# A two-stage graph network on one core: one-hots made tile by tile, 17-column edge sums, bf16 edge products, later state and row steps, and an earlier load for the first layer

## The diff under test

- One-hots: a `tensor_tensor` over three, four or thirteen tiles becomes one `tensor_scalar` per tile, against an f16 row of indices with the key as an f32 scalar. This holds for the ranks, the counts' source side, the slots, and the gathered rows and edge attributes of the layers. The rows of indices of the sort (98, 132 and 516 columns) are laid out in pieces with gaps.
- Edge attributes: the three bf16 parts are summed before the turn (17 columns in place of 51), the sums are stored as three bf16 parts, and in layers 1 and 2 their product with the weights is two bf16 matmuls of 115 and 51 rows in place of one f32 matmul of 51 rows. Copying the attributes beside the gathered rows in layer 0 moves from VectorE to ScalarE.
- In layers 1 and 2 a block's row sums are turned by a transpose into a bank of their own, and VectorE adds that bank in a second add; layer 0 keeps the f32 matmul into the group's bank.
- In the slots, "new" comes three slots after "gates" (it was one), "row" one after it, and the group's steps two slots later; tanh is written to PSUM, and some waits change with it.
- The loads of layer 0's features and first count matrices are issued behind the last dense stores of the slots; group 0 of layer 0 does all its dense products and then its gathered rows. ScalarE issues the last group's stores.

The diff, cut to its core:

```diff
-                    steps += [(base + 1 + k, s, x.n0 + i) for k, s in enumerate(("sum", "turn", "gates", "new", "row"))]
+                    steps += [(base + k, s, x.n0 + i) for k, s in ((1, "sum"), (2, "turn"), (3, "gates"), (6, "new"), (7, "row"))]
...
-        steps += [(base + 6 + k, s, x.g) for k, s in enumerate(("dev", "norm", "high", "rest", "mid", "low"))]
+        steps += [(base + 8 + k, s, x.g) for k, s in enumerate(("dev", "norm", "high", "rest", "mid", "low"))]
...
-        KEY = [big(40).bitcast(F16) for _ in range(2)]
+        KEY = [big(80) for _ in range(2)]
...
-            key = KEY[w.q % 2][:, GT * i:GT * i + GT]
-            v.tensor_tensor(OH[g % 3][:, :, :], key.unsqueeze(2).broadcast_to([P, GT, NB]),
-                            IOTM[:, :].unsqueeze(1).broadcast_to([P, GT, NB]), ALU.is_equal).then_inc(*hot.inc())
+            for c in range(GT):
+                at = GT * i + c
+                got = v.tensor_scalar(OH[g % 3][:, c, :], IOTM[:, :, 0:NB // 7], KEY[w.q % 2][:, at:at + 1], None, ALU.is_equal)
+            got.then_inc(*hot.inc())
...
-            rel = RECS[k % 2][:, par, x.at:x.at + x.n, 1]
-            v.tensor_tensor(OHS[m % 3][:, 0:x.n, :], rel.unsqueeze(2).broadcast_to([P, x.n, P]),
-                            IOTA[:, :].unsqueeze(1).broadcast_to([P, x.n, P]), ALU.is_equal).then_inc(*ohs.inc())
+            for i in range(x.n):
+                got = v.tensor_scalar(OHS[m % 3][:, i, :], I132[:, :, 0:44], RECS[k % 2][:, par, x.at + i, 1:2], None, ALU.is_equal)
+            got.then_inc(*ohs.inc())
             for i in range(x.n):
                 c = x.c0 + i
                 if c >= 8:
                     v.wait_ge(mt.sem, c - 7)
-                v.tensor_scalar(OHD[c % 8], I512[:], DSF[k % 2][:, par, x.at + i:x.at + i + 1], None,
+                v.tensor_scalar(OHD[c % 8], I516[:, :, 0:172], DSF[k % 2][:, par, x.at + i:x.at + i + 1], None,
...
-            d, e = DD[:, s2, 0:P], DD[:, s2, P:2 * P]
+            d, gb = DD[:, s2, 0:P], PS[6 + s2]
+            less, more, new = gb[:, 0:P], gb[:, 256:384], gb[:, 384:512]
...
-                v.tensor_tensor(d, XB[:, n % 4, :], TN[:, s2, :], ALU.subtract).then_inc(*dve.inc())
-                v.tensor_tensor(e, XB[:, n % 4, :], TN[:, s2, :], ALU.add).then_inc(*dve.inc())
+                v.tensor_tensor(less, XB[:, n % 4, :], new, ALU.subtract).then_inc(*dve.inc())
+                v.tensor_tensor(more, XB[:, n % 4, :], new, ALU.add).then_inc(*dve.inc())
                 v.wait_ge(dve.sem, dve.total)
-                v.tensor_tensor(d, d, RZ[:, s2, P:2 * P], ALU.mult).then_inc(*xb_free.inc())
+                v.tensor_tensor(d, less, RZ[:, s2, P:2 * P], ALU.mult).then_inc(*xb_free.inc())
                 v.wait_ge(xb_free.sem, n + 1)
-                v.tensor_tensor(y, d, e, ALU.add).then_inc(*y_done.inc())
+                v.tensor_tensor(y, d, more, ALU.add).then_inc(*y_done.inc())
...
-            v.tensor_tensor(hot[:, 0:n, :], IO256[:, :].unsqueeze(1).broadcast_to([P, n, 256]),
-                            DREL[:, GT * q:GT * q + n].unsqueeze(2).broadcast_to([P, n, 256]), ALU.is_equal).then_inc(*q0_hot.inc())
+            for i in range(n):
+                got = v.tensor_scalar(hot[:, i, :], IO256[:, :], DREL[:, GT * q + i:GT * q + i + 1], None, ALU.is_equal)
+            got.then_inc(*q0_hot.inc())
...
-                v.tensor_copy(GL[:, r % LR, :, 3 * P:XC], EAP[:, x.k % 2, BD + LT * g:BD + LT * g + LT, :, :].rearrange(
-                    "p c r k -> p c (r k)")).then_inc(*row_attr.inc())
-            v.tensor_tensor(SL[:, r % LR, :, :], RELA[:, LT * q:LT * q + LT].unsqueeze(2).broadcast_to([P, LT, P]),
-                            IOTA[:, :].unsqueeze(1).broadcast_to([P, LT, P]), ALU.is_equal).then_inc(*row_hot.inc())
+            for i in range(LT):
+                got = v.tensor_scalar(SL[:, r % LR, i, :], IOTH[:, :], RELA[:, LT * q + i:LT * q + i + 1], None, ALU.is_equal)
+            got.then_inc(*row_hot.inc())
...
-            v.tensor_tensor(OHL[:, n % 2, :, :],
-                            RECL[:, x.k % 2, 0:BD, 1].rearrange("p (j c) -> p j c", c=4)[:, :, n - x.block0].unsqueeze(2).broadcast_to([P, J, P]),
-                            IOTA[:, :].unsqueeze(1).broadcast_to([P, J, P]), ALU.is_equal).then_inc(*ohl.inc())
+            for j in range(J):
+                got = v.tensor_scalar(OHL[:, n % 2, j, :], IOTH[:, :], RECL[:, x.k % 2, 4 * j + n - x.block0, 1:2], None, ALU.is_equal)
+            got.then_inc(*ohl.inc())
...
-                v.tensor_copy(ROW[:, n % 2, P:P + 51], bank[:, 3 * P:XC]).then_inc(*attr_red.inc())
+                v.tensor_reduce(ROW[:, n % 2, P:P + 17], bank[:, 3 * P:XC].rearrange("p (r k) -> p k r", r=3), X,
+                                ALU.add).then_inc(*dve.inc())
...
-                v.tensor_tensor(AGS[:, 0:wb], HTI[:, before % 2, 0:wb], PS[before % 2][:, 0:wb], ALU.add).then_inc(*agg_done.inc())
+                dense = v.tensor_tensor(AGS[:, 0:wb], HTI[:, before % 2, 0:wb], PS[before % 2][:, 0:wb], ALU.add)
+                if before < SG:
+                    dense.then_inc(*agg_done.inc())
+                    return
+                dense.then_inc(*dve.inc())
+                v.wait_ge(dve.sem, dve.total)
+                v.wait_ge(turned.sem, GRP[before].block0 + GRP[before].nb)
+                v.tensor_tensor(AGS[:, 0:wb], AGS[:, 0:wb], PS[2][:, 0:wb], ALU.add).then_inc(*agg_done.inc())
+
+            def attr_rest():
+                v.wait_ge(t17_done.sem, 2 * (before + 1))
+                if before:
+                    v.wait_ge(tp_mid.sem, before)
+                v.tensor_tensor(TR[:, 0:wb], T17[:, before % 2, 0:wb], TP[:, before % 2, 0, 0:wb], ALU.subtract).then_inc(*tp_rest.inc())
+
+            def attr_low():
+                v.wait_ge(tp_mid.sem, before + 1)
+                v.tensor_tensor(TP[:, before % 2, 2, 0:wb], TR[:, 0:wb], TP[:, before % 2, 1, 0:wb], ALU.subtract).then_inc(*tp_rest.inc())
...
-                if n >= 2:
-                    s.wait_ge(y_done.sem, n - 1)
                 s.activation(RZ[:, s2, :], PS[6 + s2][:, 0:256], ACT.Sigmoid).then_inc(*rz_done.inc())
             if step == "new":
                 s.wait_ge(n_in.sem, n + 1)
-                s.activation(TN[:, s2, :], DD[:, s2, 0:P], ACT.Tanh).then_inc(*tanh_done.inc())
+                s.activation(PS[6 + s2][:, 384:512], DD[:, s2, 0:P], ACT.Tanh).then_inc(*tanh_done.inc())
...
+        attrs_so_far = [0]
+
+        def row_attrs_scalar(s, upto):
+            while attrs_so_far[0] < min(upto, QL):
+                r = attrs_so_far[0]
+                x = group_of(r)
+                at = BD + LT * (r - x.group0)
+                s.wait_ge(ea3.sem, x.k + 1)
+                if r >= LR:
+                    s.wait_ge(row_sum.sem, r - LR + 1)
+                s.copy(GL[:, r % LR, :, 3 * P:XC], EAP[:, x.k % 2, at:at + LT, :, :].rearrange("p c r k -> p c (r k)")).then_inc(*row_attr.inc())
+                attrs_so_far[0] += 1
...
-                    t.wait_ge(n_in.sem, n - 1)
+                    t.wait_ge(y_done.sem, n - 1)
...
-            if x.lay == 0:
-                t.wait_ge(attr_red.sem, n + 1)
-                if c == 0 and x.k:
-                    t.wait_ge(t51_done.sem, x.k)
-                t.matmul(PS[2][0:51, P * c:P * (c + 1)], ROW[:, n % 2, P:P + 51], IDN[:], start=True,
-                         stop=True).then_inc(*attr_all.inc())
             t.wait_ge(row_red.sem, n + 1)
+            if x.lay:
+                if c == 0 and x.k == SG:
+                    t.wait_ge(t17_done.sem, 2 * SG)
+                elif c == 0:
+                    t.wait_ge(agg_done.sem, x.k)
+                t.transpose(PS[2][:, P * c:P * (c + 1)], ROW[:, n % 2, 0:P], IDN[:]).then_inc(*turned.inc())
+                return
+            if c == 0 and x.k:
+                t.wait_ge(t17_done.sem, 2 * x.k - 1)
+            t.transpose(PS[2][0:17, P * c:P * (c + 1)], ROW[:, n % 2, P:P + 17], IDN[:]).then_inc(*attr_all.inc())
...
-                        got = t.matmul(PS[4 + i][:, 0:wb], MM[:, lb, P * i:P * (i + 1)], T51[:, before % 2, 0:wb], start=False, stop=True)
+                        t.matmul(PS[4 + i][:, 0:wb], MMH[:, lb - 1, cols], TL[:, before % 2, 0:wb], start=False, stop=False)
+                        got = t.matmul(PS[4 + i][:, 0:wb], MML[:, lb - 1, cols], TL[0:51, before % 2, 0:wb], start=False, stop=True)
...
-                    if d // MB < x.groups:
+                    if k and d // MB < x.groups:
...
+                if k and (d - 2) % (MB * KQ) == 0 and 1 <= (d - 2) // (MB * KQ) <= x.nb:
                     turn_tensor(t, x, (d - 2) // (MB * KQ) - 1)
+            if k == 0:
+                for g in range(x.groups):
+                    rows_tensor(t, x, g)
+                    if g % KQ == 0 and g:
+                        turn_tensor(t, x, g // KQ - 1)
+                turn_tensor(t, x, x.nb - 1)
...
+                if ("low", SG - 2) in steps:
```

(84 more changed lines are left out.)

142 lines of the change are left out of this document (78 added, 64 removed).

## What the kernel has to compute

```python
def gated(x, src, dst, typ):                      # L0
    msg = x[src] @ W_msg.T + b_msg + embed[typ]
    m = segment_sum(msg, dst, N)                  # only nodes < 12500
    r, z, n = GRU gates of (m @ W_ih.T + b_ih, x @ W_hh.T + b_hh)
    return (1 - z) * n + z * x

def gin(h, concat, p):                            # one layer of L1; a self loop at every node
    ee = edge_attr @ enc_w + enc_b
    e = concatenate([h[ei[1]], ee], 1) if concat else h[ei[1]] + ee
    a = segment_sum(e, ei[0], N)
    return relu(bn(a @ w1 + b1)) @ w2 + b2

x = layernorm(x + gated(x, src, dst, typ))
h = relu(gin(x, False, p0)); h = relu(gin(h, True, p1)); h = gin(h, True, p2)
out = layernorm(x + h)
```

## The kernel as it stood

| | |
|---|---|
| time, median of 3 | 9196.6 us (9154.8 to 9212.3) |
| the profiled execution's own time, and its span | 9196.1 us, 9192.3 us |
| PE, DVE, POOL, ACT busy | 6132.8, 3250.8, 4998.5, 1366.7 us |
| granted TensorE clock, mean | 0.805 |

### Its profile

One profiled execution on the slowest core, in us unless ns is written; L12 is line 12 of the kernel. 1 busy time (PEld: TensorE's weight loads), 2 busy tenths in 40 slices (PEclk: granted clock), 3 DMA queues, 4 the chain that ended last, 5 costly groups with the idle time before them and its releaser, 6 DMA issues.

```text
span 9192.3 us, 82317 instructions
## 1 busy us (share of the span) xinstructions
PE 6132.8 (67%) x28969; PEld 2906.4 (32%) x29103; DVE 3250.8 (35%) x8077; ACT 1366.7 (15%) x2496; POOL 4998.5 (54%) x4958
## 2 busy tenths in 40 slices
PE   3445454554645433545556998989888888889888
PEld 1112121221212212323323444444444333444443
DVE  6434353443434333645555433333111111122222
ACT  1123132222322210111111111110000000000000
POOL 5553534435354455555554766666665555666664
PEclk5677676776767766766667999999999998999999
DMA  5356574755757552222225777767666666766665
GB/s 197 85 127 160 118 175 109 174 138 137 169 124 166 134 138 68 78 82 76 78 78 153 218 215 208 219 204 235 198 199 190 195 196 207 213 198 199 206 197 174
DMA packets 1388002, 1479.03 MB, mean 161 GB/s; under 512 B 818595, under 2 KB 1125604, under 8 KB 1387596
## 3 DMA queue, kind: packets, MB, share of 16 engines
q1 hardware_dynamic: 1175100, 1124.63, 43.0%
q0 software_dynamic: 212496, 349.08, 15.1%
HBM read 1024.47 MB, written 281.76 MB: 142 GB/s over the span
## 4 chain that ended last, share of the span: by engine, by line
PE 45%; another core or an unknown queue 32%; issue 10%; DVE 8%; DMA 2%; ACT 2%; POOL 1%; SPq 0%; ACTq 0%; DVEq 0%; POOLq 0%
PE ps L2618 20%; PE ps L2409 7%; PE ps L2588 4%; PE ps L2395 2%; PE ps L2554 1%; PE ps L2469 1%; DVE BIG L1984 1%; PE ps L2556 1%; PE ps L2470 1%; DMA BIG<-MT 1%; PE ps L2541 1%; PE ps L2508 1%; POOL rec_q L2661 1%; ACT MT L2209 1%
## 5 line engine op out<-in xcount | busy, mean ns | idle before, releaser
L2694 POOL DMA_INDIRECT GL<-h_gathered,IDXA x2646 | 2683.7, 1014 | 1611.5 <-issue 698.0
L2618 PE MATMUL ps<-MS,HP 128*128 128x512 bf16 (+1 forms) x11700 | 2844.7, 387 | 60.5 <-issue 39.5
L2661 POOL DMA_INDIRECT rec_q<-BIG x1563 | 1527.2, 977 | 1882.3 <-DVE BIG L1812 1387.6
L2409 PE MATMUL ps<-MT,XPS 128*128 128x512 bf16 x3780 | 1137.7, 413 | 1217.7 <-issue 730.9
L2618 PEld LDWEIGHTS ps<-MS,HP 128*128 128x128 bf16 x11700 | 1162.5, 101 | 1397.0 <-issue 329.9
L2676 POOL DMA_INDIRECT BIG<-x_parts,SRCq x739 | 782.8, 1059 | 647.5 <-PE ps L2508 403.6
L2209 ACT CAST MT<-ps 128x512 bf16<-128x512 f32 x1274 | 737.2, 587 | 2364.2 <-remote 1271.9
L2409 PEld LDWEIGHTS ps<-MT,XPS 128*128 128x128 bf16 x3822 | 374.4, 102 | 1748.2 <-issue 885.4
L2061 DVE TENSOR_REDUCE ROW<-ps 128x128 f32<-128x384 f32 x294 | 163.0, 555 | 1924.1 <-PE ps L2588 1043.7
L1861 DVE CAST CAR<-ps 128x98 f16<-128x98 f32 x429 | 109.9, 256 | 1853.3 <-remote 1335.9
L2588 PE MATMUL ps<-GL,SL 128*128 128x384 bf16 (+1 forms) x2646 | 607.5, 339 | 33.4 <-DVE SL L2027 26.2
(11 more groups left out here) (209 smaller groups left out, 5013.5 us busy)
## 6 DMA issues: line engine op xcount, KB each, us to landing
MS<-counts SPq DMA_DIRECT2D x936, 512.0 KB
counts<-BIG SPq DMA_DIRECT2D x312, 512.0 KB
XPS<-x_parts SPq DMA_DIRECT2D x168, 384.0 KB
GL<-h_gathered,IDXA POOLq DMA_INDIRECT x2646
rec_q<-BIG POOLq DMA_INDIRECT x1563
rec_q<-BIG SPq DMA_DIRECT2D x44, 490.0 KB, 10.4
HTI<-h_cols SPq DMA_DIRECT2D x72, 256.0 KB
RECL<-rec_q SPq DMA_DIRECT2D x24, 520.0 KB
```

Of the source, the lines that this page charges most:

```text
L2409: got = t.matmul(PS[6 + x.j % 2][:, :], XPS[:, x.load % 3, i, part, :], MT[:, m % 3, 512 * i:512 * (i + 1)], start=4 * x.u + i + part == 0 ...
L2618: got = t.matmul(bank[:, 0:w].rearrange("p (b c) -> p b c", c=P), HP[:, d, part, :], MS[:, i % MR, 0:x.nb, d % MB, :], start=d + part == 0 ...
L2661: g.indirect_dma_start(out=RAd, out_offset=bass.IndirectOffsetOnAxis(ap=POSI[:, c:c + 1], axis=0), in_=RECA[q % 3][:, c - a, :], in_offset ...
L2694: g.indirect_dma_start(out=GL[:, r % LR, i, 0:3 * P], out_offset=None, in_=HGd[lay], in_offset=bass.IndirectOffsetOnAxis(ap=IDXA[:, a + i: ...
```

## Timing with the edit

New time over old: 1.0037, so close to no change.

The changed kernel takes 9212.2 us (median of 29 runs, 9176.1 to 9235.1); the kernel before took 9176.9 us in the same set (29 runs, 9138.8 to 9237.4). The ratio is 1.0037, 95% interval 1.0024 to 1.0049: about 35 us, or 0.4%, slower, where 8700 us were forecast. The profiled execution of the changed kernel took 9244.1 us, longer than any of the 29, so the stages of the two traces differ by 50 us in sum and not by 35.

The account below looks back on a forecast made before the run. No engine was held to be full; time goes in waits between engines working in order. Gains of 250 (slots), 130 (layers 1 and 2), 50 (layer 0), 40 (crossing) and 30 (sort) sum to 500 us: 8700 us, between 8450 and 9020.

Parts of the forecast that it names:

- the crossing: The stretch from the slots to layer 0: forecast to gain 40 us.
- 30 us, perhaps nothing: Sort: gain from cheaper one-hots, held to be off the path because VectorE idles 1853 us after ranks.
- The slots of the gated unit, -250 us: Slots stage, 3450 to 4900 us: a gain of 250 us, from less one-hot work and a shorter sigmoid wait.
- The 479.8 us wait for the sigmoid: Slots: VectorE's idle time before the state step, forecast nearly to vanish with "new" two slots later.
- the gathers' 1003 us: Slots: 783 us busy plus 220 us of issue, the length below which the stage cannot go.
- a possible 400: Slots: the possible gain in us, with a floor of 1003 of about 1450 us; 250 of it was taken.
- Layers 1 and 2, -130: Layers 1 and 2, TensorE 87% busy: 130 us gained from a cheaper edge-sum product and cheaper turns.
- layer 0 -50: Layer 0: 50 us gained from shorter attribute turns and less VectorE work.
- The product with the edge sums: Layers 1 and 2: 116 us in f32 becomes four bf16 matmuls a group, about 0.24 us each, 48 us.
- The turns: Layers 1 and 2: 96 us become transposes at 0.15 us each, 30 us.
- the waits for the reduced row: Layers 1 and 2: 329 us, left as they are because nothing makes the reduction start earlier.
- The rival: Small `tensor_scalar` near 0.25 us at any width: sort grows some 300 us, slots gain 100, about 9300 us; slower 0.06.

## Afterwards

### Why the prediction was wrong

The forecast was 8700 us, with a chance of 0.87 for faster by over 1% and 0.07 for a time within 1%, which is what came: 9212.2 us against 9176.9, a ratio of 1.0037 (1.0024 to 1.0049), clear of 1 on the slow side. The sum promised -500 us; the two traces give sort +118, slots with the crossing +33, layers -101, together +50. The largest miss is the slots', where 290 us were promised with the crossing and nothing came, because the gathers that GpSimd issues hold the other engines. That the kernel became slower at all has another cause, in the sort.

**Main cause of the loss: the gapped row of indices in the sort.** The counts' target one-hot, one `tensor_scalar` per tile of 128 edges, reads its 512 indices (516 with padding) as three pieces of 172 with gaps. It takes 524.0/1274 = 0.41 us of VectorE each, against 0.29 us for the contiguous row, 152 us more over the sort. With this row alone contiguous again, and every other new one-hot kept, the sort took 3383 us against 3491 to 3504 with the gaps on the same chip, and the kernel's ratio to the one before became 0.9942 (0.9906 to 0.9978), so that it was faster than the one before, by 0.6% and not by the 5% forecast. Putting all three one-hots back gave the same sort, 3386 us, and the kernel before has 3389 there. The other new one-hots add 135 us of VectorE work and cost nothing.

**The sort, "30 us, perhaps nothing" because VectorE idles 1853 us after the ranks.** Two errors. I took the new one-hots for cheaper, and they are dearer: 0.19 us for 98 columns (0.14 per tile before), 0.21 for 132 (0.17), 0.41 for 516 (0.29). And I took idle time summed over the stage for slack in every part of it. Most of the idle time lies in the bursts of 64 scatters, some 82 us each, in which VectorE is 17 to 18% busy. In the quiet stretches of some 64 us between them it was 67% busy before and is 79% busy now. The last 20 of them take 69.2 us on average in place of 64.0, and 60.2 with the contiguous row; the bursts did not grow. That the gapped row passes what VectorE had free there is argued from these numbers, and was not tried in steps.

**The slots of the gated unit, -250 us.** This is the step that failed most. VectorE's work fell, though by 140 us (789 to 649) where some 220 were expected: a 256-column one-hot costs 0.22 us and not 0.16. The 479.8 us wait for the sigmoid vanished. The end was not as forecast: 1530 us became 1563. What failed is the overlap. The prediction took the gathers' 1003 us for a floor beside which the other engines work, and so 250 us of a possible 400 as free to gain. The runs show that they hold the rest. With one gather per slot in place of four the changed stage took 869 us in place of 1564, that is 1.25 us less for each gather left out, the full time between two gathers; with all gathers but a sixth of the bytes 1553 us; the kernel before with one gather per slot 1019 us. So the change saves 150 us of the engines' own work (one run of each), and this comes out only where the gathers are few. The waits only moved: as the sigmoid's went, TensorE's wait for ScalarE's copy of the turned sums rose from 356.8 to 478.2 us. With the steps put back to their old slots the sigmoid wait was 739.6 us and the stage 1579 us: a wait of that size was worth 15 to 45 us. By what the gathers hold the engines (their number, the rows that they fetch, or the long rows in which they are issued) stays open.

**Layers 1 and 2, -130, with layer 0 -50 and the crossing -40.** Right in direction: the three layers gained 101 us between the traces, and on the experiments' chip 132 us (4175 us with the old layers, 4043 with the new, one run each). The layers' two sizes were off. The product with the edge sums fell from 116 to 79 us and not to 48, since a bf16 matmul of 512 columns takes 0.40 us there and not 0.24; no row stood behind the 0.24, and it is near what such matmuls cost in the long rows of the dense products (2786.9/11232 = 0.25 us). The turns fell from 96 to 64 us and not to 30, since one transpose between other work takes 0.33 us; the 0.15 us came from transposes four in a row. That the waits for the reduced row stay was nearly right, 329 to 288 us. The crossing shows no gain either: from the last gather of the slots to the first dense product it took 101 us before and 100 us after.

**The rival, a floor of 0.25 us for a small `tensor_scalar` and about 9300 us**, was near the price (0.19 to 0.22 us up to 256 columns in the sort and the slots) and off in the effect: with these prices and the contiguous row the sort lost nothing.

In the sum, the slots and the crossing missed by 290 + 33 = 323 us, the sort by 30 + 118 = 148, the layers by 180 - 101 = 79: together the 550 us between -500 and +50.

### What to carry to other kernels

Read slack in the stretch in which the engine works, not over the stage: an engine that idles 1800 us of 3400 can still be the last one in every quiet stretch of 60 us. Before a layout with gaps is taken to relieve another engine, compare both sides per instruction: here 34 ns off a scatter were bought with 124 ns on a one-hot. Where indirect DMAs are issued in long rows, count them as time in which the other engines mostly stand after the first 10 us of a row, and cut their number before moving steps or shortening the others' work. Issuing the same number in shorter rows is the next thing to try; no run here did.

### What the runs showed of the hardware

- While GpSimd issues indirect DMAs back to back, some 1.25 us apart, the other engines go on at first and then nearly stop. Over the sort of the kernel before, TensorE is busy 0.25 of the time within such rows and 0.80 of the rest, VectorE 0.21 and 0.68, ScalarE 0.09 and 0.45. Over the slots of the changed kernel TensorE is busy 0.86 of the first 10 us of a row and 0.05 of the time from 15 to 25 us. ScalarE's start came 19 us after the last recorded matmul that it waited for. Taking away three of four gathers gave 695 us back, taking away five sixths of the bytes 11 us. No run shows by what mechanism the releases come late.
- A row of indices in three pieces costs VectorE 0.12 us more than a contiguous one of 512 columns, and the scatters beside it are 34 ns shorter (962 against 996 ns). The Trainium skill, "SBUF — State Buffer", section "Who interferes with whom", says that VectorE and GpSimd share one pair of ports; the sign of the 34 ns agrees with it. The sort was shorter all the same with the contiguous row.
- The granted TensorE clock followed the pauses: 0.91 in a quiet stretch and 0.60 in the burst behind it, a mixture of the levels 1.2 and 2.4 GHz. With one gather per slot the clock of the slots rose from 0.65 to 0.78 and the same f32 product took 825 in place of 989 ns, so part of what the gathers cost is paid in slower matmuls (TensorE's busy time in the slots 708 in place of 818 us).
